# A projection that takes both column halves of each head in turn

**Trace summary.** One profiled execution on the slowest core, in us unless ns is written; L12 is line 12 of the kernel. 1 busy time (PEld: TensorE's weight loads), 2 busy tenths in 40 slices (PEclk: granted clock), 3 DMA queues, 4 the chain that ended last, 5 costly groups with the idle time before them and its releaser, 6 DMA issues. The chain is left out here.

```text
span 3099.1 us, 39391 instructions
## 1 busy us (share of the span) xinstructions
PE 2934.0 (95%) x14134; PEld 2396.3 (77%) x14144; DVE 2283.1 (74%) x3330; ACT 1929.3 (62%) x2627; POOL 1126.7 (36%) x670
## 2 busy tenths in 40 slices
PE   7999999998999999999999889989999999999999
PEld 6878788886888888888888667766876777777787
DVE  5878778786888888888888454787466678887733
ACT  4665666665888888888888587544333456555511
POOL 5728268887233333333332455443100221111100
PEclk9999999999999999999999999999999999999999
DMA  5455434444222222222221577543644562222211
GB/s 180 142 175 165 141 125 142 146 136 151 91 79 79 90 89 79 79 96 79 79 94 61 180 271 270 200 132 136 237 177 170 176 223 84 82 82 82 69 34 58
DMA packets 231489, 399.89 MB, mean 129 GB/s; under 512 B 19840, under 2 KB 106880, under 8 KB 229248
## 3 DMA queue, kind: packets, MB, share of 16 engines
q1 hardware_dynamic: 225792, 372.22, 35.8%
q0 software_dynamic: 5504, 25.17, 2.4%
HBM read 279.48 MB, written 117.83 MB: 128 GB/s over the span
## 5 line engine op out<-in xcount | busy, mean ns | idle before, releaser
L1120 DVE CUSTOM_DVE_ANT_0 at_sc<-at_s,at_mk 128x1024 f32<-128x1024 f32 x256 | 312.1, 1219 | 108.7 <-issue 107.2
L1135 DVE TENSOR_TENSOR at_ptl<-at_t,at_pth 128x512 fp32r<-128x512 f32 x512 | 326.8, 680 | 32.0 <-ACT at_pth L1082 31.7
L1082 ACT ACTIVATE at_pth<-at_t 128x512 fp32r<-128x512 f32 x512 | 276.8, 594 | 99.6 <-PE at_t L1182 99.3
L1072 ACT ACTIVATE at_pr<-at_sc,at_low 128x1024 f32<-128x1024 f32 x256 | 295.5, 1154 | 64.3 <-DVE at_low L1120 35.3
L134 PE MATMUL fr_acc<-fr_xh,fr_wh 128*128 128x512 f32 x768 | 300.2, 391 | 7.7 <-POOL fr_wl L726 5.9
L136 PE MATMUL fr_acc<-fr_xh,fr_wl 128*128 128x512 f32 x768 | 299.3, 390 | 0.0
L135 PE MATMUL fr_acc<-fr_xl,fr_wh 128*128 128x512 f32 x768 | 299.3, 390 | 0.0
L1182 PE MATMUL at_t<-ident,at_pr 128*128 128x128 f32 x2048 | 269.3, 274 | 24.1 <-DVE at_ptl L1135 23.8
L1182 PEld LDWEIGHTS at_t<-ident,at_pr 128*128 128x128 f32 x2048 | 235.3, 140 | 70.0 <-issue 36.3
L243 ACT ACTIVATE fr_nf_above<-fr_nf_raw,sharp 128x1024 f32<-128x1024 f32 (+1 forms) x196 | 215.8, 1102 | 113.6 <-DVE fr_nf_val L269 52.7
L134 PE MATMUL tl_pa<-tl_ring_h 128*128 128x512 f32 x512 | 212.2, 414 | 41.0 <-POOL tl_ring_l L1999 22.9
(11 more groups left out here) (229 smaller groups left out, 7879.5 us busy)
## 6 DMA issues: line engine op xcount, KB each, us to landing
tl_ring<-o_d SPq DMA_DIRECT2D x128, 256.0 KB, 3.8
tl_ring<-in_L_xattn_wo SPq DMA_DIRECT2D x128, 256.0 KB, 4.5
tl_raw<-dq SPq DMA_DIRECT2D x63, 512.0 KB, 3.7
fr_raw<-in_L_xattn_wq SPq DMA_DIRECT2D x32, 512.0 KB, 4.7
q_d<-fr_res SPq DMA_DIRECT2D x64, 256.0 KB, 2.4
rows<-q_d SPq DMA_DIRECT2D x64, 256.0 KB, 2.7
at_inv_row<-r_d SPq DMA_DIRECT2D x64, 256.0 KB, 3.5
o_d<-at_ot SPq DMA_DIRECT2D x64, 256.0 KB, 2.0
```

The source lines that it names most:

```text
L1072: act.activation(pr[:, n % 2], sc[:, n % 2], ACT.Exp, bias=low[:, n % 2:n % 2 + 1], scale=-1.0, accum_out=sums[:, h % 2, quarter:quarter + ...
L1082: act.activation(pt[0][:, h % 2, j * HALF:(j + 1) * HALF, (n % QT) * P:(n % QT + 1) * P], t_ps[:, j], ACT.Copy).then_inc(t_hi.sem, 1)
L1120: dve.tensor_tensor_reduce(sc[:, n % 2], s_ps[:, n % 2], mk[:, bb * QT + n % QT], -1.0, -NEG, ALU.add, ALU.min, low[:, n % 2:n % 2 + 1]).t ...
L1135: dve.tensor_tensor(pt[1][sl], t_ps[:, j], f32(pt[0][sl]), ALU.subtract).then_inc(t_lo.sem, 1)
```

**Starting point.**

| what | value |
|---|---|
| median of 3 runs | 3098.54 us (3097.5 to 3099.24) |
| profiled execution | 3100.92 us, its span 3099.1 us |
| TensorE busy over the span | 95% |
| first projection matmul | at 1745.32 us, after 12.05 us of idle TensorE |
| VectorE adds the first sweep | from 1852.40 us |
| VectorE adds the second sweep | from 1953.68 us |
| first gate matmul, after the fourth sweep | at 2212.1 us |

**Task.**

```
def layer0_attention(x, context, wq, wk, wv, wo):         # x: (2, 512, 1024), context: (2, 1024, 1024)
    ...
    attn = softmax(q @ k.T / sqrt(128) + mask)            # 32 query heads, 8 key heads, head width 128
    out = (attn @ v).transpose(0, 2, 1, 3).reshape(2, 512, 4096)
    return out @ wo                                       # wo: (4096, 1024)

x = x + layer0_attention(layernorm(x), ...)
h = layernorm(x)
x = x + h * w_sum + top8(softmax(h @ router.T + bias)) @ expert_bias
x = x + fake_quant(layernorm(x)) @ fake_quant(context)
x = x + (silu(h2 @ dq1.T) * (h2 @ dq2.T)) @ dq3.T         # h2 = layernorm(x), dq = NF4 round trip of w1, w2, w3
```

**Patch.** Slots 0 to 63 now take head 0 left, head 0 right, head 1 left, and so on, all of batch 0. An even slot loads and splits mixed values and weights; an odd slot loads and splits its half of wo alone and uses the mixed values of the slot before it, whose ring place is held until both are done. The left half collects in `pa`, the right half in `pc` and `pt`, so that eight banks are in use until slot 64. The NF4 ramps of units 0 to 3 are both in SBUF (4 KB more per partition); from unit 4 on the second ramp is in `pt` as before. The columns of the codes' sums go from slots 56 and 57 to 67 and 68, and the turn of the router's weights from 50 and 51 to 65 and 66.

```diff
@@ -158,6 +158,7 @@
             self.ramps = [above[:, k] for k in range(2)]
             self.val = sb("nf_val", [P, 2, D], F32)
             self.am = sb("nf_am", [P, 2, 3, self.NB], F32)
+        self.moved = None
         self.loaded = [sem("nf_loaded0"), sem("nf_loaded1")]
         self.stored = [sem("nf_stored0"), sem("nf_stored1")]
         self.seq = event("nf_seq")
@@ -167,6 +168,9 @@
         self.stepped = event("nf_stepped", 2 * ND4)
         self.finished = event("nf_finished", 2)
 
+    def ramps_of(self, n):
+        return self.moved[1] if self.moved and n >= self.moved[0] else self.ramps
+
     def blocks(self, ap, width):
         return ap[:, 0:width].rearrange("p (n b) -> p n b", b=BLK)
 
@@ -229,7 +233,7 @@
     def above_scalar(self, act, n, s, steps, width=D):
 
         w = slice(0, width)
-        x, fold = self.raw[:, s, w], self.ramps[1][:, w]
+        x, fold = self.raw[:, s, w], self.ramps_of(n)[1][:, w]
         for j in steps:
             f = j - NP4
             if f < 0:
@@ -240,7 +244,7 @@
                     act.wait_ge(self.stepped.sem, n * ND4 + 2 * ND4)
                 else:
                     act.wait_ge(self.stepped.sem, n * ND4 + 2 * ND4 + j - 1)
-                act.activation(self.ramps[j % 2][:, w], x, ACT.Relu,
+                act.activation(self.ramps_of(n)[j % 2][:, w], x, ACT.Relu,
                                bias=self.sharp[:, j:j + 1], scale=SHARP).then_inc(self.above_done.sem, 1)
             elif f < len(FOLDS):
                 scale, _, slope = FOLDS[f]
@@ -256,10 +260,10 @@
 
     def step_vector(self, dve, n, s, steps, before, width=D):
         w = slice(0, width)
-        x, v, fold = self.raw[:, s, w], self.val[:, s, w], self.ramps[1][:, w]
+        x, v, fold = self.raw[:, s, w], self.val[:, s, w], self.ramps_of(n)[1][:, w]
         for j in steps:
             if j < NP4:
-                above = self.ramps[j % 2][:, w]
+                above = self.ramps_of(n)[j % 2][:, w]
                 dve.wait_ge(self.above_done.sem, n * NA4 + (j + 1))
                 if j == 0:
                     dve.wait_ge(self.stored[s], before * 16 + 16)
@@ -1218,7 +1222,7 @@
     NI = HC + EARLY
 
     def __init__(self):
-        self.slots = [("head", q // HQ, q % HQ) for q in range(self.FIRST)]
+        self.slots = [("head", *self.head(q)) for q in range(self.FIRST)]
         self.turn_no, self.turn_slot, self.turns = {}, {}, {}
         self.item_slot, self.fetches = {}, {}
         self.gate_no, self.a_no, self.h_until = {}, {}, {}
@@ -1231,6 +1235,17 @@
         for k in range(0, len(self.y_list[self.NI // 2 - 1]), 2):
             self.slots.append(("down", self.NI // 2 - 1, k))
         self.total = len(self.slots)
+
+    def head(self, q):
+
+        return (q % 2, q // 2) if self.double(q) else divmod(q, HQ)
+
+    def double(self, q):
+        return 0 <= q < 2 * HQ
+
+    def whole(self, q):
+
+        return not self.double(q) or q % 2 == 0
 
     def chunk(self, i):
         return i if i < self.EARLY else i - self.EARLY
@@ -1314,7 +1329,7 @@
         return [(s[1], s[2]), (s[1], s[2] + 1)] if s[0] == "down" else []
 
     def swept(self, q):
-        return [q // HQ - 1] if 0 < q <= self.FIRST and q % HQ == 0 else []
+        return {2 * HQ - 1: [0], 2 * HQ: [1], 3 * HQ: [2], 4 * HQ: [3]}.get(q, [])
 
 
 class Chain:
@@ -1409,7 +1424,7 @@
         sb, ps, sem, event = tools = make_tools(ctx, nc, "tl")
         plan = Plan()
         FIRST, NI, TOTAL = plan.FIRST, plan.NI, plan.total
-        chain = Chain(plan.BASE, (plan.BASE[0] - 8, plan.BASE[1] - 16), plan.BASE[0] - 14)
+        chain = Chain(plan.BASE, (plan.BASE[0] + 3, plan.BASE[1] - 16), plan.BASE[0] + 1)
         REST = HF - (HC - 1) * P
 
         X = sb("X", [P, TT, D], F32)
@@ -1441,7 +1456,7 @@
             colsum = sb_first("colsum", [P, D], F32)
             rows = sb_first("rows", [P, 2, D], F32)
             codes = sb_first("codes", [P, 2, D], BF16)
-            above = (sb_first("above", [P, D], F32)[:], pt[:].rearrange("p s n -> p (s n)"))
+            above = sb_first("above", [P, 2, D], F32)
             nf1_buffers = [sb_first(f"nf{k}", [P, 2, D], F32) for k in range(2)] + [above, am1]
             ring = sb_first("ring", [P, 4, 2, 512], F32)
             ring_h = sb_first("ring_h", [P, plan.RING, 2, 512], F32R)
@@ -1480,6 +1495,9 @@
         rounding = words(two, 6016, 2)
 
         nf1 = Nf4(make_tools(ctx, nc, "t1"), sharp, buffers=nf1_buffers)
+
+        MOVED = 4
+        nf1.moved = (MOVED, [above[:, 0], pt[:].rearrange("p s n -> p (s n)")])
         nf2 = Nf4(make_tools(ctx, nc, "t2"), sharp, buffers=[words(two, 2048 * k, 2048, 2, D) for k in range(3)] + [am2])
 
         ring_in = [sem(f"ring_in{k}") for k in range(4)]
@@ -1534,6 +1552,19 @@
 
         C_END = len(chain.dve_no)
         RING, LEAD = plan.RING, plan.RING - 2
+
+        def ring_landed(q):
+            return 16 * sum(2 if plan.whole(k) else 1 for k in range(q % 4, q + 1, 4))
+
+        def ring_parts(q):
+            return slice(0 if plan.whole(q) else 1, 2)
+
+        def sweep_bank(w, t):
+            return pa[:, t] if w != 1 else (pc if t < 2 else pt)[:, t % 2]
+
+        def ring_free(q):
+
+            return q - RING + (2 if plan.double(q - RING) and plan.whole(q - RING) else 1)
         NC = B * KT
 
         CONTEXT_FROM = 5
@@ -1582,12 +1613,13 @@
             w3v = dq3.rearrange("(c p) h -> p c h", p=P)
 
             def load_head(q):
-                w, h = divmod(q, HQ)
+                w, h = plan.head(q)
                 b, n = divmod(w, 2)
                 if q >= 4:
                     k = q - 4
                     sp.wait_ge(ring_lo_d if k % 2 else ring_lo_p, k // 2 + 1)
-                sp.dma_start(ring[:, q % 4, 0], o_d[h][:, b * SQ:(b + 1) * SQ]).then_inc(ring_in[q % 4], 16)
+                if plan.whole(q):
+                    sp.dma_start(ring[:, q % 4, 0], o_d[h][:, b * SQ:(b + 1) * SQ]).then_inc(ring_in[q % 4], 16)
                 sp.dma_start(ring[:, q % 4, 1], wo[h * DH:(h + 1) * DH, n * 512:(n + 1) * 512]).then_inc(ring_in[q % 4], 16)
 
             def load_context(n):
@@ -1698,10 +1730,10 @@
         @block.scalar
         def _(act):
             def high(q):
-                act.wait_ge(ring_in[q % 4], 32 * (q // 4 + 1))
+                act.wait_ge(ring_in[q % 4], ring_landed(q))
                 if q >= RING:
-                    act.wait_ge(heads, q - RING + 1)
-                act.activation(ring_h[:, q % RING], ring[:, q % 4], ACT.Copy).then_inc(ring_hi, 1)
+                    act.wait_ge(heads, ring_free(q))
+                act.activation(ring_h[:, q % RING, ring_parts(q)], ring[:, q % 4, ring_parts(q)], ACT.Copy).then_inc(ring_hi, 1)
 
             def scale_context(n):
                 act.wait_ge(k_ready, 1)
@@ -1805,6 +1837,8 @@
                 for kind, b, t, h in chain.due("act", q):
                     link(kind, b, t, h)
                 for u, j in of1(spread1.steps, q):
+                    if (u, j) == (MOVED, 0):
+                        act.wait_ge(o_added, 2 * QT)
                     nf1.above_scalar(act, u, u % 2, [j])
                 for u, j in of2(spread2.steps, q):
                     nf2.above_scalar(act, u, u % 2, [j])
@@ -1820,7 +1854,8 @@
 
             def low(q):
                 dve.wait_ge(ring_hi, q + 1)
-                dve.tensor_tensor(ring_l[:, q % RING], ring[:, q % 4], f32(ring_h[:, q % RING]), ALU.subtract).then_inc(ring_lo_d, 1)
+                dve.tensor_tensor(ring_l[:, q % RING, ring_parts(q)], ring[:, q % 4, ring_parts(q)],
+                                   f32(ring_h[:, q % RING, ring_parts(q)]), ALU.subtract).then_inc(ring_lo_d, 1)
 
             def add_heads(w):
                 b, n = divmod(w, 2)
@@ -1829,7 +1864,7 @@
                         dve.wait_ge(x_in[b * QT + t], 16)
                     dve.wait_ge(swept, w * QT + t + 1)
                     sl = (slice(None), b * QT + t, slice(n * 512, (n + 1) * 512))
-                    dve.tensor_tensor(X[sl], pa[:, t], X[sl], ALU.add).then_inc(o_added, 1)
+                    dve.tensor_tensor(X[sl], sweep_bank(w, t), X[sl], ALU.add).then_inc(o_added, 1)
 
             def product(i, j):
                 dve.wait_ge(gated, plan.gate_no[i, j, 1] + 1)
@@ -1996,7 +2031,8 @@
         def _(pool):
             def low(q):
                 pool.wait_ge(ring_hi, q + 1)
-                pool.tensor_tensor(ring_l[:, q % RING], ring[:, q % 4], f32(ring_h[:, q % RING]), ALU.subtract).then_inc(ring_lo_p, 1)
+                pool.tensor_tensor(ring_l[:, q % RING, ring_parts(q)], ring[:, q % 4, ring_parts(q)],
+                                   f32(ring_h[:, q % RING, ring_parts(q)]), ALU.subtract).then_inc(ring_lo_p, 1)
 
             def clip_context(n):
                 pool.wait_ge(ctx_rounded, n + 1)
@@ -2060,13 +2096,14 @@
         @block.tensor
         def _(pe):
             def project(w, h):
-                q = w * HQ + h
```

(12 more changed lines are left out.)

**Outcome.** Change in run time: -0.27%.

The changed kernel took 3088.3 us (median of 20 runs) against 3097.6 us for the kernel before on the same chips: a ratio of 0.9973, 95% interval 0.9967 to 0.9980, so 9 us faster where 23 were forecast. The profiled execution has a span of 3089.2 us.

What follows compares the result with a forecast made beforehand. Transfers were taken to bound the first two sweeps: 48.7 MB, 178 us, next to TensorE's 174, so about 181 us, a gain of 28; 4 to 5 us moved later leave net -23 us: 3075.5 us, range 3067 to 3088.

Steps and rivals of the forecast that it cites:

- the 8.4 MB that the change saves: First two sweeps: dropping 32 loads of 256 KB, of some 57 MB, saves 31 us of transfer at 273 GB/s.
- the bound: First two sweeps: 48.7 MB of transfers, 178 us at 273 GB/s, next to TensorE's 174 us; about 181 us expected.
- slow-clock time: First two sweeps: with the columns matmuls, the rest of about 35 us of slack beyond TensorE's idle gaps.
- the ramp buffers: NF4 ramps: the late buffer switch was said to cost nothing visible; no time was given for it.
- the boundary wait: Between the two sweeps: TensorE's wait of 6.2 us goes, as both sweeps write banks of their own.
- the moved columns: Columns and router transposes move from the first two sweeps into the third, 4 to 5 us, not counted as gain.
- the copies: ScalarE in the first two sweeps: 32 of the 64 copies are halved, about 16 us less.
- VectorE's halved subtractions: First two sweeps: all VectorE subtractions there are halved; no time was given for it.
- GpSimd's subtractions: First two sweeps: none of the 2.57 us subtractions are halved, as they fall on the whole items.
- the sweeps get shorter: First two sweeps: from about 209 us to about 181 us, a gain of 28.
- the danger named: A whole item's ring slot held until both halves are used stalls each pair over 1 us, giving 3108 us; slower 0.03.

**Why the prediction was wrong.**

**The main cause.** The transfers did not hold the first two projection sweeps, so the 8.4 MB that the change saves, priced at 31 us, were worth 2.3 us. The change brought 9.3 us in all, 8.8 of them in these two sweeps (209.95 to 201.1 us). By kernels that each had one more part of the change, the two sweeps went from 210.0 us to 214.4 with the ramp buffers in SBUF alone, 213.6 with the new order, banks and later columns, 208.5 with VectorE's subtractions halved, 203.4 with ScalarE's copies halved and 201.1 with the loads halved. So the halved splits are the gain (10.2 us), the halved loads add 2.3 us, the order 0.8 us, and the ramps take 4.4 us back. The 0.8 and the 2.3 us are no larger than what one execution may differ from the next; the halved splits are clear in the times too (3101.2 to 3093.6 us), and the ramps (0.16%, 0.07 to 0.26%).

**How the gain reached the time.** A head's twelve matmuls take 2.72 us at 2.4 GHz, 64 of them 174 us. What the sweeps take beyond that is TensorE's waits, half of the time worked at 1.2 GHz, and 3 to 7 us of column matmuls and small delays:

| kernel | two sweeps, us | TensorE's waits, us | worked at 1.2 GHz, us |
|---|---|---|---|
| before | 210.0 | 17.3 | 23.3 |
| before, both ramps in SBUF | 214.4 | 21.6 | 22.6 |
| changed, all items loaded and split whole | 213.6 | 23.1 | 22.4 |
| changed, whole loads and whole copies | 208.5 | 22.6 | 11.5 |
| changed, whole loads | 203.4 | 18.7 | 9.8 |
| changed | 201.1 | 16.8 | 10.5 |
| changed, context stores two slots later | 201.3 | 16.4 | 13.6 |
| changed, VectorE on the whole items | 200.9 | 15.0 | 18.2 |
| changed, code of the context a slot later | 197.3 | 14.3 | 7.5 |
| changed, context thinned out | 189.2 | 8.2 | 7.5 |

From the kernel before to the changed one the waits fell by 0.5 us and the loss to the clock by 6.4 us; the rest is that 4.6 us of columns and router work left these sweeps and 2.7 us of small delays came. In the kernel before the clock fell four times in the two sweeps, each time in or behind a wait (2.1, 4.0, 6.2 and 3.0 us); in the changed kernel twice, behind waits of 2.5 and 2.0 us, and not behind its longest, 3.0 us. So the same sum of waits cost less when it came in shorter pieces, and how much less is in part chance, as each row is one execution.

**Failed: the bound.** The prediction took the sweeps to be held by the transfer rate (8.4 MB less at 273 GB/s, 31 us) with TensorE's 174 us close behind, and so came to 181 us. They took 201.1 us: of the 35 us above TensorE's 174, in which the prediction counted slow-clock time without a term of its own, 27 stayed where 7 were expected to. The transfers were not the bound: with the 8.4 MB loaded again and never read the kernel moved 281 GB/s and its sweeps took only 2.3 us more, still 6.5 us less than before the change with the same bytes. That ScalarE waited 30.6 us for the weights was read as a slow transfer. It was mostly a late one: a load can only be issued once the split of four items earlier has freed its buffer, and with fewer bytes under way a load of wo still took 4.7 us from issue to landing (median; 5.1 before) and ScalarE still waited 27.6 us. What holds the sweeps is the loop of split and reload, run by engines that take their work in order and have the context tiles between. The chain of waits of the changed kernel shows one turn of it (start us, us, what; the short pieces that the view calls issue are left out):

```profile
1765.28 0.96 ACT tl_ring_h L1736
1766.30 2.40 POOL tl_ring_l L2034
1768.79 1.48 POOL tl_rows L2039
1770.30 1.16 ACT tl_codes L1753
1771.47 0.33 SPq L1632
1771.84 0.43 SPq L1628
1772.32 0.45 SPq L1622
...
1773.11 4.41 DMA tl_ring<-in_L_xattn_wo
```

A copy, GpSimd's subtraction, the clip of a context tile behind it, the code of that tile on ScalarE, the store on SyncE, and only then the next load, whose landing is 4.4 of the 12.2 us of this turn. With two of ScalarE's three operations per context tile and the clip left out, and the same bytes moved, the sweeps fell from 201.1 to 189.2 us and the kernel took 3075.1 us. Moving the code one slot later, with all work kept, brought 3.8 us of it (3084.2 us), though by four runs whose interval touches that of the changed kernel. So it is likely in part waiting in the fixed order, and the rest the work itself; how the other 8 us divide between ScalarE's two operations and GpSimd's clip was not taken apart. Loosening one link alone, SyncE's store two slots later, brought nothing (201.3 us, 3092.7 us), and neither did VectorE, the faster engine, for the whole items (200.9 us, 3088.6 us): there the waits for splits fell by 5 us, and a wait for the adds and the clock took as much back. The Trainium skill, "PSUM — Partial Sum Buffer", Engine vs sequencer instructions, calls the queues of ScalarE, VectorE and GpSimd strict FIFO. The trace agrees: ScalarE's 14.3 us of waits for the clip stood ahead of the copies listed behind them.

**Failed: the ramp buffers, which had no term.** The prediction put the late switch of the buffers at nothing and gave none to what comes with it, the second ramp in SBUF instead of PSUM for units 0 to 3. That costs 4.4 us. With both ramps in SBUF VectorE's NF4 steps took 1.67 us on average in place of 1.22 and 1.32, and the kernel before with this buffer alone took 3102.2 us, 0.16% more. How the longer steps reach TensorE was not taken apart.

**Failed: the boundary wait.** The prediction counted the 6.2 us wait for the adds as saved. It did vanish, but the order, the banks and the columns together brought 0.8 us, and TensorE's waits in the two sweeps were 21.6 us without them and 23.1 us with them. That the ring fills while TensorE waits, so that a wait saved at one place comes back at another, fits this and is not shown by itself.

**Failed the other way: the moved columns.** They were to add 4 to 5 us after slot 64. That stretch took 256.9 us before and 256.7 us after. They filled part of a wait of 6.5 us at its beginning, of which 3.0 us were left and a new one of 1.6 us, and the 10.2 us at 1.2 GHz that had followed that wait did not come: all of TensorE's waits there fell only from 27 to 26 us, and the granted clock rose from 0.94 to 0.97.

**Mis-sized: the copies.** ScalarE's copies were put at 16 us less; by the means of one (1.05 and 0.85 us, 64 times) it is 13 us, of which the sweeps saw 5.1. VectorE's halved subtractions, which got no time in the sum, brought as much by the same profiles.

**Held:** GpSimd's subtractions stay as they are, the sweeps get shorter, and the danger named, a ring place held for two slots, did not come. ScalarE's waits for TensorE rose from 0.5 to 7.9 us, but all of them ended by 1768.0 us, and TensorE's first wait in the sweeps came at 1795 us.

**What to carry to other kernels.**

An engine that waits for a transfer has met either a slow transfer or one issued late: see what the issue waited for, and how much the DMA engines carry elsewhere, before bytes are priced at the present rate. In a producer loop between in-order engines, the stages that run beside it (here the context tiles) are part of its length, and freeing one link moves the wait to the next; take the floor from a run without the side work. A sum of waits is not their cost: look at the granted clock behind them as well, as here the waits stayed at 17 us and the clock gave 6. A buffer moved from PSUM to SBUF to make room is a change with a price of its own, to be read from the instructions that read it.

**What the runs showed of the hardware that was not expected.**

VectorE's time for the same subtraction doubles when GpSimd is at work. Of the subtractions of 512 columns in the two sweeps of the changed kernel, the nine with no GpSimd instruction beside them took 0.69 us each, and the 21 that had one beside them for over half of their time took 1.41 us on average, up to 2.44. The timeline of the changed kernel (start us, us):

```profile
1800.13 2.37 POOL L2034 TENSOR_TENSOR tl_ring_l<-tl_ring,tl_ring_h 128x1024 fp32r<-128x1024 f32 x1 [3.29 <-ACT tl_ring_h L1736]
...
1802.77 0.69 DVE L1857 TENSOR_TENSOR tl_ring_l<-tl_ring,tl_ring_h 128x512 fp32r<-128x512 f32 x1 [4.86 <-ACT tl_ring_h L1736]
...
1805.85 2.41 POOL L2034 TENSOR_TENSOR tl_ring_l<-tl_ring,tl_ring_h 128x1024 fp32r<-128x1024 f32 x1 [3.35 <-ACT tl_ring_h L1736]
...
1807.36 1.45 DVE L1857 TENSOR_TENSOR tl_ring_l<-tl_ring,tl_ring_h 128x512 fp32r<-128x512 f32 x1 [2.77 <-ACT tl_ring_h L1736]
```

The first subtraction of 512 columns began after GpSimd's had ended (1802.50) and took 0.69 us; the second began 0.9 us before GpSimd's end (1808.26) and took 1.45 us, ending 0.55 us after it. GpSimd feels it too: in the kernel before its subtraction took 2.39 us with VectorE idle and 2.75 us with VectorE at work for over half of it. The Trainium skill, "SBUF — State Buffer", Who interferes with whom, says that a VectorE instruction with two SBUF inputs contends with a GpSimd instruction that reads SBUF, and that one with at most one such input does not, outside certain modes. The traces agree with both: with its ramp in PSUM the NF4 step stayed at 1.22 us, also where GpSimd was at work beside it (7 of 11), and with both inputs in SBUF it took 1.22 us beside an idle GpSimd and 1.67 us on average.
